# Two-layer graph kernel: first loads on two queues, the first tile in halves, projections between the passes, gates inside row 0

## What was changed

SyncE loads `lin_W` first and then tile 0 in two halves, each with a semaphore; ACT issues the loads of `neigh_W` and of the first block of x. `w` and `W_agg` are loaded at job 4. Cast and split of tile 0 are done by halves, with the projection of block 0 between them. In every later job of row 0, ACT and DVE take cast and split ahead of the projection's copy and split. PE projects block p + 1 between the `adj_hi` and the `adj_lo` pass of tile p, and the `adj_hi` pass runs all chunks with the high features before all with the low ones, so that `h_lo` is waited for in the middle. The gates are computed in jobs 10 (ACT) and 11 (DVE).

```diff
@@ sync @@
-            sp.dma_start(w_sb[:, :], w_nodes).then_inc(w_in, 16)
-            sp.dma_start(neigh_w[:, :], neigh_W).then_inc(weights_in, 16)
             sp.dma_start(lin_w[:, :, :], lin_WT).then_inc(weights_in, 16)
-            sp.dma_start(x_cols[:, 0, :], xT[:, 0:BLOCK]).then_inc(x_in[0], 16)
+            for n in range(HALVES):
+                cols = slice(n * HALF_COLS, (n + 1) * HALF_COLS)
+                sp.dma_start(raw(0)[:, cols], adj_tiles[0, :, cols]).then_inc(first_in[n], 16)
             for p in range(len(JOBS)):
-                if p + 1 < TILES:
-                    sp.dma_start(x_cols[:, p + 1, :], xT[:, (p + 1) * BLOCK:(p + 2) * BLOCK]).then_inc(x_in[p + 1], 16)
+                if 0 < p < TILES:
+                    sp.dma_start(x_cols[:, p, :], xT[:, p * BLOCK:(p + 1) * BLOCK]).then_inc(x_in[p], 16)
...
-                sp.dma_start(raw(slot), adj_tiles[b * TILES + tile, :, :]).then_inc(tile_in[slot], 16)
+                if p:
+                    sp.dma_start(raw(slot), adj_tiles[b * TILES + tile, :, :]).then_inc(tile_in[slot], 16)
                 if p == RING:
+                    sp.dma_start(w_sb[:, :], w_nodes).then_inc(w_in, 16)
                     sp.dma_start(agg_w[:, :], W_agg).then_inc(agg_w_in, 16)
@@ scalar @@
-            act.wait_ge(w_in, 16)
-            nc.scalar.activation(gate[:, :], w_sb[:, :], ACT.Sigmoid).then_inc(gate_made, 1)
-            nc.scalar.preload_act_table(ACT.Sqrt)
+            act.dma_start(neigh_w[:, :], neigh_W).then_inc(neigh_in, 16)
+            act.dma_start(x_cols[:, 0, :], xT[:, 0:BLOCK]).then_inc(x_in[0], 16)
...
+            def first_cast(n):
+                act.wait_ge(first_in[n], 16)
+                cols = slice(n * HALF_COLS, (n + 1) * HALF_COLS)
+                return nc.scalar.copy(adj_hi[:, 0, cols], raw(0)[:, cols])
+
+            first_cast(0).then_inc(first_hi_made, 1)
             project_hi(0)
-            for p in range(len(JOBS) + TAIL):
+            first_cast(1).then_inc(hi_made, 1)
+            for p in range(1, len(JOBS) + TAIL):
                 if p < len(JOBS):
                     slot, loads, _ = PLACES[p]
-                    if 0 < p < TILES:
-                        project_hi(p)
...
                     nc.scalar.copy(adj_hi[:, p % HI_BUFS, :], raw(slot)).then_inc(hi_made, 1)
+                    if p < TILES:
+                        project_hi(p)
+                    if p == GATE_JOB:
+                        act.wait_ge(w_in, 16)
+                        nc.scalar.activation(gate[:, :], w_sb[:, :], ACT.Sigmoid).then_inc(gate_made, 1)
+                        nc.scalar.preload_act_table(ACT.Sqrt)
@@ vector @@
-            dve.wait_ge(gate_made, 1)
...
+            def gates():
+                dve.wait_ge(gate_made, 1)
...
+            def first_split(n):
+                cols = slice(n * HALF_COLS, (n + 1) * HALF_COLS)
+                return nc.vector.tensor_tensor(adj_lo[:, 0, cols], raw(0)[:, cols],
+                                               adj_hi[:, 0, cols].bitcast(F32), ALU.subtract)
+
+            dve.wait_ge(first_hi_made, 1)
+            first_split(0).then_inc(first_lo_made, 1)
             project_lo(0)
-            for p in range(len(JOBS) + TAIL):
+            dve.wait_ge(hi_made, 1)
+            first_split(1).then_inc(lo_made, 1)
+            for p in range(1, len(JOBS) + TAIL):
                 if p < len(JOBS):
-                    if 0 < p < TILES:
-                        project_lo(p)
...
                                             adj_hi[:, p % HI_BUFS, :].bitcast(F32), ALU.subtract).then_inc(lo_made, 1)
+                    if p < TILES:
+                        project_lo(p)
+                    if p == GATE_JOB + 1:
+                        gates()
@@ tensor @@
             project(0)
-            project(1)
...
                     if r == 0:
-                        pe.wait_ge(h_lo_made, tile + 1)
-                    pe.wait_ge(hi_made, p + 1)
+                        pe.wait_ge(h_hi_made, tile + 1)
+                    if p:
+                        pe.wait_ge(hi_made, p + 1)
                     for bank_, feat_hi, feat_lo, first, _ in feats:
-                        for k in range(TILE_CHUNKS):
-                            hi = adj_hi[:, p % HI_BUFS, k * BLOCK:(k + 1) * BLOCK]
-                            nc.tensor.matmul(bank_[:, :], feat_hi[:, chunk + k, :], hi, start=(first and k == 0), stop=False)
-                            done = nc.tensor.matmul(bank_[:, :], feat_lo[:, chunk + k, :], hi, start=False, stop=False)
+                        halves = [range(TILE_CHUNKS)] if p else [range(0, TILE_CHUNKS // 2), range(TILE_CHUNKS // 2, TILE_CHUNKS)]
+                        for n, chunks in enumerate(halves):
...
+                            for feat in (feat_hi, feat_lo):
+                                if feat is h_lo and r == 0:
+                                    pe.wait_ge(h_lo_made, tile + 1)
+                                for k in chunks:
+                                    done = nc.tensor.matmul(bank_[:, :], feat[:, chunk + k, :],
+                                                            adj_hi[:, p % HI_BUFS, k * BLOCK:(k + 1) * BLOCK],
+                                                            start=(first and feat is feat_hi and k == 0), stop=False)
                     done.then_inc(hi_used, 1)
-                    pe.wait_ge(lo_made, p + 1)
+                    if p + 1 < TILES:
+                        project(p + 1)
+                    if p:
+                        pe.wait_ge(lo_made, p + 1)
...
                     done.then_inc(tile_used, 1)
-                    if 2 <= p + 2 < TILES:
-                        project(p + 2)
```

More of the change, by code:

```diff
@@ L28 @@
 MOST_SHARED = 10
+HALVES = 2
+HALF_COLS = TILE_COLS // HALVES
 def shared(b):
@@ L76, in place_tiles @@
         loads[slot] += 1
-        placed.append((slot, loads[slot], free))
+        placed.append((slot, loads[slot] - (slot == 0), free))
         free_at.append((p, slot))
@@ L94 @@
 TAIL = 13
+GATE_JOB = 10
 def steps_due(steps, p):
@@ L167, in graph_two_layers @@
         w_in = sem("w_in")
+        neigh_in = sem("neigh_in")
+        first_in = [sem(f"first_in{n}") for n in range(HALVES)]
         x_in = [sem(f"x_in{t}") for t in range(TILES)]
@@ L189, in graph_two_layers @@
         h_lo_made = sem("h_lo_made")
+        first_hi_made = sem("first_hi_made")
+        first_lo_made = sem("first_lo_made")
         hi_made = sem("hi_made")
@@ L352, in _ @@
         def _(dve):
-            dve.wait_ge(gate_made, 1)
[L354 to L360, removed]
             dve.wait_ge(ident_made, 1)
-            dve.wait_ge(weights_in, 32)
+            dve.wait_ge(weights_in, 16)
             nc.vector.tensor_tensor(m_w[:, :], lin_w[:, 0, :], ident[:, :], ALU.add).then_inc(m_made, 1)
@@ L365, in _ @@
             nc.vector.tensor_scalar(g_w[:, :], g_raw[:, :], g_raw[:, LAST:FEAT], None, ALU.subtract).then_inc(g_shifted, 1)
+            def gates():
+                dve.wait_ge(gate_made, 1)
+                nc.vector.tensor_scalar(keep[:, :], gate[:, :], -1.0, 2.0, ALU.mult, ALU.add).then_inc(kept_made, 1)
+                dve.wait_ge(kept_made, 1)
+                nc.vector.reciprocal(keep[:, :], keep[:, :]).then_inc(inv_kept_made, 1)
+                dve.wait_ge(inv_kept_made, 1)
+                nc.vector.tensor_tensor(gate[:, :], gate[:, :], keep[:, :], ALU.mult).then_inc(gate_scaled, 1)
+                nc.vector.scalar_tensor_tensor(out=eps_kept[:, :], in0=keep[:, :], scalar=EPS, in1=keep[:, :],
+                                               op0=ALU.mult, op1=ALU.mult)
             def project_lo(t):
@@ L452, in _ @@
         def _(pe):
-            pe.wait_ge(weights_in, 32)
+            pe.wait_ge(weights_in, 16)
+            pe.wait_ge(neigh_in, 16)
             nc.tensor.matmul(turned[:, 0:FEAT], neigh_w[:, :], lin_w[:, 1, :], start=True, stop=True).then_inc(g_summed, 1)
@@ L507, in _ @@
                     if r == 0:
-                        pe.wait_ge(h_lo_made, tile + 1)
-                    pe.wait_ge(hi_made, p + 1)
+                        pe.wait_ge(h_hi_made, tile + 1)
+                    if p:
+                        pe.wait_ge(hi_made, p + 1)
                     for bank_, feat_hi, feat_lo, first, _ in feats:
-                        for k in range(TILE_CHUNKS):
-                            hi = adj_hi[:, p % HI_BUFS, k * BLOCK:(k + 1) * BLOCK]
-                            nc.tensor.matmul(bank_[:, :], feat_hi[:, chunk + k, :], hi, start=(first and k == 0), stop=False)
-                            done = nc.tensor.matmul(bank_[:, :], feat_lo[:, chunk + k, :], hi, start=False, stop=False)
+                        halves = [range(TILE_CHUNKS)] if p else [range(0, TILE_CHUNKS // 2), range(TILE_CHUNKS // 2, TILE_CHUNKS)]
+                        for n, chunks in enumerate(halves):
+                            if p == 0:
+                                if n == 0:
```

(14 more changed lines are left out.)

## What the kernel has to compute

```python
def layer0(x, adj, neigh_W, lin_W):
    h = x @ neigh_W.T
    deg = adj.sum(axis=1, keepdims=True) + 1.0
    h = adj @ h / deg
    return jnp.concatenate([x, h], axis=-1) @ lin_W.T

def layer1(x, adj, w, W_agg):
    agg = relu((adj @ x) @ W_agg)
    s = sigmoid(w)[:, None]
    return s * agg + (1.0 - s) * x

x = layernorm(x + layer0(x, adj, ...))     # x: 8192 x 128, adj: 8192 x 8192, float32
x = layernorm(x + layer1(x, adj, ...))
```

## Baseline

| what | value |
|---|---|
| time, median of 3 runs | 1471.85 us |
| the profiled execution's own time | 1470.51 us |
| its span in the trace | 1468.1 us |
| PE busy | 1450.4 us (99%) |
| DVE busy | 1032.5 us (70%) |
| ACT busy | 875.0 us (60%) |
| first PE instruction (weights product) | 4.16 us |
| first main matmul (tile 0) | 13.18 us |
| second tile's first main matmul | 19.54 us |
| third tile's first main matmul | 23.21 us |
| DMA moved, 10 to 15 us and 30 to 40 us | 423 and 343 GB/s |

### One profiled run, no edit

One profiled execution on the slowest core, in us unless ns is written; L12 is line 12 of the kernel. 1 busy time (PEld: TensorE's weight loads), 2 busy tenths in 40 slices (PEclk: granted clock), 3 DMA queues, 4 the chain that ended last, 5 costly groups with the idle time before them and its releaser, 6 DMA issues.

```text
span 1468.1 us, 16491 instructions
## 1 busy us (share of the span) xinstructions
PE 1450.4 (99%) x6594; PEld 1206.9 (82%) x6594; DVE 1032.5 (70%) x733; ACT 875.0 (60%) x698; POOL 25.5 (2%) x55
## 2 busy tenths in 40 slices
PE   7999999999999999999999999999999999999997
PEld 6888888888888888888888888888888888888886
DVE  5887787577475665646464646445898989998997
ACT  5676666556455453535353535334778777778876
POOL 0000000000000000000000000000000000000000
PEclk9999999999999999999999999999999999999999
DMA  9999898787686776757575757567999999999990
GB/s 338 332 375 351 322 365 316 263 323 295 231 320 223 280 254 232 274 198 285 196 271 201 271 195 287 184 240 303 422 421 400 390 405 379 381 410 394 386 367 29
DMA packets 65307, 444.39 MB, mean 303 GB/s; under 512 B 7696, under 2 KB 8080, under 8 KB 13136
## 3 DMA queue, kind: packets, MB, share of 16 engines
q1 hardware_dynamic: 61632, 431.55, 77.3%
q0 software_dynamic: 3600, 11.80, 2.2%
HBM read 435.19 MB, written 8.13 MB: 302 GB/s over the span
## 4 chain that ended last, share of the span: by engine, by line
PE 97%; DMA 1%; ACT 1%; DVE 1%; issue 0%; SPq 0%; ACTq 0%
PE acc L519 25%; PE acc L513 25%; PE acc L514 25%; PE acc_partial L514 6%; PE acc_partial L513 6%; PE acc_partial L519 6%; DMA ring<-adj_tiles 1%; PE turned L483 1%; PE resid L473 1%; PE h_ps L462 1%; ACT adj_hi L347 1%; PE turned L478 0%; DVE adj_lo L446 0%; ACT part L310 0%; ACT stage L331 0%
## 5 line engine op out<-in xcount | busy, mean ns | idle before, releaser
L446 DVE TENSOR_TENSOR adj_lo<-ring,adj_hi 128x2048 fp32r<-128x2048 f32 x304 | 696.0, 2290 | 384.2 <-ACT adj_hi L347 382.8
L347 ACT CAST adj_hi<-ring 128x2048 fp32r<-128x2048 f32 x304 | 581.9, 1914 | 491.6 <-PE acc_partial L514 285.8
L513 PE MATMUL acc<-adj_hi,h 128*128 128x512 f32 x1024 | 402.4, 393 | 4.0 <-ACT adj_hi L347 4.0
L514 PE MATMUL acc<-adj_hi,h 128*128 128x512 f32 x1024 | 399.7, 390 | 0.0
L519 PE MATMUL acc<-adj_lo,h 128*128 128x512 f32 x1024 | 274.9, 390 | 0.3 <-DVE adj_lo L446 0.2
L446 DVE TENSOR_TENSOR adj_lo<-late_ring,adj_hi 128x2048 fp32r<-128x2048 f32 x103 | 235.8, 2289 | 34.2 <-ACT adj_hi L347 33.2
L513 PE MATMUL acc<-adj_hi,x_hi 128*128 128x512 f32 x604 | 236.4, 391 | 0.0
L347 ACT CAST adj_hi<-late_ring 128x2048 fp32r<-128x2048 f32 x103 | 197.2, 1915 | 65.2 <-PE acc L514 51.1
L514 PE MATMUL acc<-adj_hi,x_lo 128*128 128x512 f32 x604 | 235.1, 389 | 0.0
L513 PEld LDWEIGHTS acc<-adj_hi,h 128*128 128x128 f32 x1024 | 192.8, 188 | 43.6 <-issue 4.4
L519 PEld LDWEIGHTS acc<-adj_lo,h 128*128 128x128 f32 x1024 | 192.6, 188 | 41.5 <-DVE adj_lo L446 1.1
(11 more groups left out here) (56 smaller groups left out, 392.1 us busy)
## 6 DMA issues: line engine op xcount, KB each, us to landing
ring<-adj_tiles SPq DMA_DIRECT2D x304, 1024.0 KB, 5.5
late_ring<-adj_tiles SPq DMA_DIRECT2D x103, 1024.0 KB, 7.8
x_cols<-xT SPq DMA_DIRECT2D x16, 256.0 KB, 7.8
partials<-stage POOLq DMA_DIRECT2D x15, 256.0 KB, 3.8
partial_in<-partials POOLq DMA_DIRECT2D x15, 256.0 KB, 6.9
out<-stage POOLq DMA_DIRECT2D x15, 256.0 KB, 6.4
out<-stage SPq DMA_DIRECT2D x1, 256.0 KB, 2.0
setup<-lin_WT SPq DMA_DIRECT2D x1, 128.0 KB, 2.5
```

The lines of the kernel that those rows point to most:

```text
L347: nc.scalar.copy(adj_hi[:, p % HI_BUFS, :], raw(slot)).then_inc(hi_made, 1)
L446: nc.vector.tensor_tensor(adj_lo[:, p % LO_BUFS, :], raw(PLACES[p][0]), adj_hi[:, p % HI_BUFS, :].bitcast(F32), ALU.subtract).then_inc(lo_ ...
L513: nc.tensor.matmul(bank_[:, :], feat_hi[:, chunk + k, :], hi, start=(first and k == 0), stop=False)
L514: done = nc.tensor.matmul(bank_[:, :], feat_lo[:, chunk + k, :], hi, start=False, stop=False)
```

## A guess before measuring

The prediction took PE to bound the kernel, busy for 1450.4 of 1468.1 us. Start -2.0, row 0's order +0.7 and gates +3.4 summed to +2.1 us, so about 1473.7 us, range 1469.3 to 1477.5.

## On the chip

The edit hardly moved the run time (+0.14%).

The changed kernel takes 1471.53 us (median of 22 executions, 1470.43 to 1474.82) and the kernel before 1469.85 us beside it (22 executions, 1467.55 to 1473.73). The ratio is 1.0014, with a 95% interval of 1.0008 to 1.0020: slower by 1.7 us between the medians and by about 2 us by the ratio, so by 0.1 to 0.2%. All medians are over fast executions; in one experiment (row 0 two blocks ahead) two of the eleven took 2467 and 3769 us and are left out.

A forecast was written before the change was run, and what follows sets the result against it.

The forecast's parts named there:

- The bound: Whole kernel: PE sets the time, busy 1450.4 of 1468.1 us; only an earlier start and stalls put into row 0 count.
- The start: First tiles of row 0: first main matmul near 8 us instead of 13.2, tile 1 about 1.4 us earlier; gain 2.0 us.
- The new order: Row 0's tiles: a loop over two tiles takes 7.3 to 7.4 us against 7.26 for PE; 0.05 us per tile, 0.7 us.
- The gates: Row 0, job 10 and a tile later: 2.8 us on ACT plus 0.6 of DVE's 1.2 us showing; cost 3.4 us.
- The way to the other side: Row 0: tile 1 in by 11 us, half the gates hidden; 4 us gained less 1.7 lost, near 1469; chance 0.18.

## Afterwards

### Why the prediction was right, and which of its terms were off

The main cause of the measured outcome, a kernel slower by 1.7 to 2 us (ratio 1.0014), is the gates in row 0. Two table loads and a sigmoid keep ACT for 2.86 us (48.86 to 51.72 us) between the projection's copy of tile 10 and the cast of tile 11, and cast, split and low projection of tile 11 pass the delay on whole; PE waits 1.22 and 1.24 us, and tile 11 and the next take 3.05 us more than they otherwise do. With the gates back at the start and everything else as changed, the kernel took 0.9992 of the time before, and with them in row 9 0.9998: by the median spans 2.8 and 2.4 us less than the changed kernel's 1468.9. And the kernel before, with nothing but the gates moved into row 0, took 1.0013.

- The bound. The prediction held that PE sets the time and that only the start and new stalls in row 0 count. Right in the main: from 200 to 1400 us PE idles for 0.12 us in the profiled trace of the kernel before and not at all in that of the changed one, and of the 4.1 us between their spans 3.65 lie ahead of the first residual product.
- The start, given as a gain of 2.0 us. The direction was right, and the terms were not. The first main matmul came at 9.3 us instead of 8, since x landed only for 6.5 us. Tile 1 landed 3.5 us earlier (cast at 10.83 against 14.30), not 1.4: the prediction moved it only by its earlier issue. One block of x less goes ahead of it (256 KB, about 0.6 us at the 423 GB/s of the trace, an estimate), and DMA ran fuller between 4 and 8 us (387 against 248 GB/s); what of the rest is chance of the one execution isn't shown. In the profiled traces the gain at the third tile is 3.05 us, and 3.4 in a second trace of the changed kernel (two of its executions were profiled), but the profiled execution of the kernel before was a slow one here. The same kernel with only the gates moved started its first main matmul 0.37 us sooner and reached the projection behind its third tile 1.52 us sooner (24.51 against 26.03). The 1.15 us between are time at the lower clock, which is 0.62 of full speed on average from 16 to 20 us in the one and 0.93 in the other. Over many executions, the version with the gates back at the start is 1.0 us under the kernel before in median span (1466.1 against 1467.1; the interval of its time reaches 1.0001), and with 1.4 us lost to the order this makes a start worth about 2.4 us, an estimate from those two numbers.
- The new order, given as 0.05 us per tile and 0.7 us in all: after a projection its copy, cast, split and low projection take 5.35 us, and four matmuls of 0.91 us and the next projection of 1.05 close a loop over two tiles. The mechanism was right and the size too small: the loop closes in 7.49 us (3.81 + 3.68), where 7.3 to 7.4 were summed and PE alone needs 7.26. That is 0.12 us per tile and 1.4 us over the twelve tiles from the third on. With PE two blocks ahead again in row 0, the period was 3.63; of the 1.4 us the median spans show 0.5 and the traces 0.7 to 1.35, so the mechanism is shown and its full size is not. In the traces of the changed kernel the 5.35 us come out as given, and the mis-sized term is the last one: from the end of the low projection to the next projection it is 1.09 us and not 0.91 (27.64 to 28.73 us in the first trace). Ahead of the four matmuls stand the hand-over of `h_lo` and the load of its first part, from 27.64 us on. Such hand-overs can be seen in the weight loads, here in the second trace of the changed kernel:

```profile
22.72 0.76 PEld L557 LDWEIGHTS acc<-adj_hi,h 128*128 128x128 f32 x4 [0.18 <-ACT h L291]
...
23.64 0.78 PEld L557 LDWEIGHTS acc<-adj_hi,h 128*128 128x128 f32 x4 [0.16 <-DVE h L393]
```

  In most tiles PE's load of the next features waits 0.16 to 0.29 us for `h_hi` or `h_lo`, and PE's own waits list none of it, since the matmuls before are recorded as running until then.
- The gates, given as 2.8 us on ACT plus 0.6 us of DVE, 3.4 in all. Measured 2.97 at tile 11 and 0.08 at the next, 3.05 in all. The 0.6 us put down for DVE were too much. Its gate work (1.17 us) puts off the next split by about 1.1 us, but PE gets to that tile late, and its load of `h_lo` waits 0.36 us where it waits 0.16 to 0.29 elsewhere. With DVE's part moved to row 9, the two steps of PE were the same to 0.02 us (at the lower clock in both traces). The place in ACT's order mattered more than the prediction said. The gates stood between a copy and the cast that PE's loop waits for, so nothing of them was hidden. In the old order, where they stood ahead of the copy, 1.2 us of them fell into ACT's idle time, and the same work cost 1.57; in row 9, where PE needs no projection, it cost 0.59. In the new order too ACT idles 1.3 to 1.4 us before each copy. Gates placed there might cost about 1.3 us less, an estimate that no run tested.
- The way to the other side, to near 1469 us: tile 1 landed by 11 us, and half of the gates hidden. It came true in its first half only. Tile 1 was in by 10.83 us, but nothing of ACT's 2.86 us was hidden. (As it stands, 4 us less 1.7 gives 1469.5, and the order's 0.7 is left out of it.)
- What the prediction left out: behind the stall the clock can fall. In the first trace of the changed kernel the granted clock was 0.50 (1.2 GHz) for 6.8 us from the second of two waits of 1.33 and 1.25 us on, and the two tiles cost 5.72 us instead of 3.05. In the second trace, with waits of 1.22 and 1.24, it stayed at 1.00. Three of 22 executions have a span above 1471 us and the lowest average clock (0.996), as with the fall; it makes the slow tail and not the median.

In sum, by the traces: about 2.4 us won at the start, 1.4 lost to the order, 3.05 lost to the gates, +2.05 us, against 1.8 between the median spans and 1.7 between the median times. The first two are not measured apart by times: what these show is the 1.0 us between them. The terms of the forecast were off by 0.4, 0.7 and 0.35 us, and it was close in part by luck: a start and a gates term that were wrong to one side offset an order that was wrong to the other. The time itself, 1473.7 us, lies 2.2 above the 1471.53 measured: it starts from 1471.85 us, the median of three executions, where 22 give 1469.85 (and 1471.85 + 2.1 would be 1473.95). The largest chance, 0.47, was given to a change within 0.2%, and 0.14% is one.

The Trainium skill, in "ScalarE: Activation LUTs", section "What ACT_TABLE_LOAD costs", gives about 1283 ns for a table load and about 1380 ns more for a drain at each switch to another set. The trace agrees with the first (1.28 us) and not with the second: two switches and the sigmoid took 2.86 us in all, back to back, so no such drain shows. By the page the gates would have kept ACT for about 5.6 us, an estimate from its figures and the sigmoid's 0.26 us; the measurement decides.

### What to carry to other kernels

Ask of each piece of work not whether its engine has idle time on average, but whether it stands on a loop that closes through the bound engine, and at which point of it: ACT was 60% busy here, and 2.86 us on it cost 3.05 us between a copy and the cast that was due, but 1.57 where ACT would have waited in any case. A setup step that is hidden at the start, behind loads that are waited for in any case, was free there (first main matmul at 9.00 us with it, 9.27 without); before it is moved, look at what the first work would wait for without it. And when two changes go in together, try each alone: here, by the median spans, the one gave about 1 us and the other took nearly 3.

### What the runs showed of the hardware that was not expected

- A pair of waits of 1.2 to 1.3 us, with PE busy 1.38 or 1.50 of the 3 us that end inside the second, was followed by a fall of the granted clock to 1.2 GHz in one execution and not in another of the same kernel. The Trainium skill says in "TensorE: Matmul & The Clock Gate", section "What's actually happening", of the rise at a kernel's start that its point varies from run to run. The traces agree: the projection of block 1 (eight instructions, at 12.8 to 12.9 us) took 1.91, 1.68 and 1.07 us in three of them, and the fall varies as well.
- The granted clock in the trace isn't a full witness at the very start. In the changed kernel it reads 1.00 between 7 and 13 us, while the projections of blocks 0 and 1 took 2.05 us (at 6.50) and 1.91 us (at 12.82) against 1.05 later, and 1.91 us is what they take at the lower level (at 58.83, granted 0.50). Durations of a known instruction tell more.
- The same loads in the same order let the first cast begin at 6.21, 6.25, 6.26, 6.86 and 7.15 us in five traces of kernels with the same start. A difference under a microsecond at the start can't be read from one trace.
